# A decoder layer: weight sums one step sooner, LN3 rounded from the sum in PSUM, silu whole for the last two tiles, and two orders changed

## The chip, the cores and the metric

One Trainium2 chip, of which this kernel uses one core. The metric is the device time of one execution in microseconds. The profile's own span is somewhat shorter than that time, since it leaves out what lies around the program.

## The reference: what is computed

B = 8 sequences of S = 100 rows with D = 512 columns go through a gated linear scan, an attention over a context of T = 722 rows, and a feed-forward block with I = 2048 inner columns whose weights and rows are quantised. Each is preceded by a layer norm and added to its input:

```
x = x + attn(layernorm(x));  x = x + xattn(layernorm(x), ctx, ctx, mask);  x = x + ffn(layernorm(x))
attn:  g, v, d = x Wg' + bg, x Wv' + bv, x Wd' + bd;  h_t = a_t h_(t-1) + sigmoid(g) tanh(v),  a = 0.001 + 0.998 sigmoid(d)
xattn: softmax(mask(q k' / sqrt(D))) v,  q, k, v from Wq, Wk, Wv
weight_quant(w): s = 1 / clip(mean|w|, 1e-5);            clip(round(w s), -1, 1) / s
act_quant(x):    s = 127 / clip(max|x| of the row, 1e-5); clip(round(x s), -128, 127) / s
ffn:   gate = silu(act_quant(x) weight_quant(w_gate)');  up = ...w_up;  act_quant(gate * up) weight_quant(w_down)'
```

## The kernel before, in words

The order of every engine is written out by hand; engines meet through semaphores, and each engine runs its own list strictly in order. The 800 rows of x lie in NT = 7 tiles: six of 128 rows, and tile SMALL = 3 of 32. Examples (sequences) are numbered b = 0 to 7, tiles f (or t) = 0 to 6.

First stage, steps j = 0 to 7: half of the rows (j < 4, then j >= 4) times a block of 128 columns. TensorE makes three products for a step, i = 0, 1, 2 (`sru`), into banks 0 to 2 for even and 3 to 5 for odd j; ScalarE takes their tanh (`sru_tanh`, after the scan of step j - 1); VectorE makes the scan (`sru_scan`); TensorE transposes it back (`turn_scan`) and VectorE adds it to x1 (`add_scan`). Between them lie the transposes of the normalised rows (`turn_rows` on TensorE, `rows_hi` on ScalarE, `rows_lo` on VectorE), the high and low parts of the weights (`weights_hi` on ScalarE, `weights_lo` on POOL), and the mean of |w| of the feed-forward weights. Of the latter ScalarE sums chunks as listed in `ABS_AT` (step: [(matrix, chunk), ...], run at the end of that step's part), VectorE sums one chunk, TensorE adds over partitions (`weight_total(0)` at step 3, between two transposes, into bank 5), VectorE makes the scale (`weight_scale(0)`, behind the scan of step 2) and rounds the weights (`weight_round`, as in `ROUND_AT`). Since bank 5 is also that of the third product of odd steps, `sru(3, 2, 3)` waits for the first step of `weight_scale(0)`.

Then attention per example b: scores in two halves (`scores(b, hf)`), softmax, `turn_p`, `pv`, `scale_y`, `turn_y`, and the product with Wv per tile (`xv(t)`). From example 3 on, the context is split into high parts (ScalarE: `cols_hi` makes ctxT_hi, `ctx_rows_hi` makes ctx_hi) and low parts (POOL: `cols_lo` at line 571, `rows_lo` at line 580; one piece, line 1770, on VectorE). VectorE makes the low part of q (`q_lo`, line 1521). The function `both(b, f)` on each engine is the list of a stage: attention of example b and feed-forward of tile f = b - 2.

The feed-forward of a tile: VectorE adds x1 to the attention's result (`ln3_sum`), makes mean and variance, POOL makes rstd (`ln3_rstd`), VectorE normalises into a PSUM bank (`ln3_norm`), finds the largest magnitude and rounds to int16 q3i (`ln3_round`). TensorE turns q3i (`turn_q3`), VectorE copies it to h3T (`copy_q3`). `gate_up(f, c)` makes four chunks of 512 columns of gate and of up, in banks 2 and 4, or 3 and 5. ScalarE takes tanh of half the gate, VectorE multiplies (tanh + 1) by the gate and by up, and takes the row maxima (`hidden`, `hidden_max`); the hidden row is rounded to hqi, turned (`turn_hid`), copied to hidT and multiplied by w_down (`down`); `result` adds x2 and SP stores it. The small tile handles its four chunks in four groups of 32 partitions (`gate_up_small`, `hidden_small`, `down_small`, `sum_groups`). For the last two tiles ScalarE copies up to SBUF (`copy_up`) and POOL multiplies (`BY_POOL`), with the last chunk of tile 6 on VectorE.

Of the kernel before, what the change touches and what calls it, by code (L numbers as in the profile page):

```python
# [15 lines left out]
P = 128  # L16
# [5 lines left out]
def decoder_layer(nc, x, ctx_rows, ctx_cols, mask, WgT, bg, WvT, bv, WdT, bd, Wq, Wk, WxvT,  # L22
# [31 lines left out]
    ABS_AT = {1: [(0, 0), (0, 1)], 2: [(0, 3), (1, 0), (1, 1)], 3: [(1, 2), (1, 3)]}  # L54
# [6 lines left out]
    with ExitStack() as ctx:  # L61
# [254 lines left out]
        x2_ready = sem("x2_ready")  # L316
        ln3_step = sem("ln3_step")
# [27 lines left out]
        passed = sem("passed")  # L345

        LN3 = 9
# [40 lines left out]
        def h3_bank(f):  # L388

            return bank[0] if f == NT - 1 else bank[2]  # L390
# [230 lines left out]
        def _(pe):  # L621
# [240 lines left out]
            def gate_up(f, c, halfway=None):  # L862
# [23 lines left out]
            def gate_up_small():  # L886

                f, n = SMALL, ROWS[SMALL]
                pe.wait_ge(h3T_ready, f + 1)
                for i, (w, done) in enumerate(((w_gate, gate_mm), (w_up, up_mm))):  # L890
# [30 lines left out]
            def turn_hid(f, half, to):  # L921
                n = ROWS[f]

                pe.wait_ge(*((hqi_ready_a, f - NT + 3) if half == 1 and f >= NT - 2 else (hqi_ready, f + 1)))
# [34 lines left out]
            def both(b, f):  # L959
# [108 lines left out]
        def _(act):  # L1068
# [135 lines left out]

            def copy_up(n):
# [16 lines left out]
            def copy_hid(f, half, at):  # L1222
                act.wait_ge(hid_turned, 2 * f + half + 1)
                n = ROWS[f]
                if half == 0 and f > 0:
# [23 lines left out]
            def both(b, f):  # L1249
# [9 lines left out]
                if b < B - 2:  # L1259
                    q_hi(b + 2)  # L1260
                cols_hi(b + 1, 1)
                for c in range(1 if f == SMALL else NC):
                    tanh_gate(f, c, f % 2)
                if f == SMALL:
                    scale_y(b)
# [3 lines left out]
                    cols_hi(b + 2, 0)  # L1269
# [43 lines left out]
            q_hi(4)  # L1313
            cols_hi(3, 1)
# [23 lines left out]
            copy_hid(f, 1, psT)  # L1338
# [5 lines left out]
        def _(dve):  # L1344
# [220 lines left out]
            def ln3_sum(f, par):  # L1565
                n = P
                dve.wait_ge(xv_mm, f + 1)
                dve.tensor_tensor(x2_of(f)[0:n, :], psY[0:n, :], x1[0:n, f, :], ALU.add).then_inc(x2_ready, 1)

            def ln3_mean(f, par):  # L1570
                n, n0 = P, LN3 * f
                dve.wait_ge(x2_ready, f + 1)
                dve.bn_stats(stats[0:n, 0, :], x2_of(f)[0:n, :]).then_inc(ln3_step, 1)
# [4 lines left out]
            def ln3_quant(f, par):  # L1578
                ln3_norm(f, par)
                ln3_round(f, par)  # L1580

            def ln3_norm(f, par):
                n, n0 = P, LN3 * f
                h3 = h3_bank(f)
                if f == 0:

                    dve.wait_ge(PT_hi_ready, 9)
                dve.wait_ge(rstd3_ready, f + 1)
                dve.tensor_scalar(h3[0:n, :], x2_of(f)[0:n, :], mv[0:n, 0, 0:1], rstd[0:n, 0:1],
                                  ALU.subtract, ALU.mult).then_inc(ln3_step, 1)  # L1590

            def ln3_round(f, par):
                n, n0 = P, LN3 * f
                h3 = h3_bank(f)
# [349 lines left out]
```

## Time and profile before

| | us |
|---|---|
| median of 3 runs | 289.34 (289.21 to 291.02) |
| the profiled execution | 289.0 |
| its span in the profile | 286.9 |
| TensorE busy | 272.3 |
| VectorE busy | 216.1 |
| ScalarE busy | 148.9 |
| POOL busy | 101.1 |

A busy share is an average over stages. The granted TensorE clock was full throughout. A wait in a row, in brackets at its end, is the idle time of that engine ahead of the row's first instruction, and who ended it. Times in rows are microseconds from the start of the span.

### The profile page before, as it was taken

How to read it: one execution, taken by the hardware profiler on the slowest of the kernel's cores; microseconds unless marked ns; L12 is line 12 of the kernel's file. 1: busy time of each engine (PE TensorE's matmuls, PEld its weight loads, DVE VectorE, ACT ScalarE, POOL GpSimd, SP SyncE). 2: the span in 40 equal slices, each digit the busy share in tenths (PEclk: the TensorE clock that was granted, in tenths of full speed). 3: DMA queues.
4: the chain of work that ended last, by engine and by line, in shares of the span. 5: the costliest groups of instructions: out<-in, count | busy, mean ns of one | idle time of the engine just before them, and what ended most of it. 6: DMA issues, size and time to landing. Idle time of an engine off the chain costs nothing.

```text
span 286.9 us, 4110 instructions
## 1 busy us (share of the span) xinstructions
PE 272.3 (95%) x1469; PEld 196.8 (69%) x1480; DVE 216.1 (75%) x467; ACT 148.9 (52%) x235; POOL 101.1 (35%) x74
## 2 busy tenths in 40 slices
PE   6999998999999999999998999999999799999985
PEld 6689997999997694547455558658657447654444
DVE  2777898988976795604899796988795888647992
ACT  1557199920784433323455744853726733615661
POOL 1107650003002000005404882684393890824530
PEclk9999999999999999999999999999999999999999
DMA  6999991069069962538443226343538110000002
GB/s 240 391 370 418 319 409 57 1 237 347 3 206 335 368 243 60 185 112 280 158 165 103 42 100 226 86 142 119 190 106 266 43 49 0 0 11 28 0 1 75
DMA packets 23410, 46.57 MB, mean 162 GB/s; under 512 B 1354, under 2 KB 9802, under 8 KB 22366
## 3 DMA queue, kind: packets, MB, share of 16 engines
q1 hardware_dynamic: 23390, 46.31, 46.7%
q8 instruction: 12, 0.20, 0.3%
q14 instruction: 8, 0.07, 0.1%
HBM read 44.66 MB, written 1.64 MB: 161 GB/s over the span
## 4 chain that ended last, share of the span: by engine, by line
PE 60%; DVE 18%; POOL 6%; ACT 6%; DMA 5%; issue 3%; SPq 2%; ACTq 0%; DVEq 0%
PE bank L882 10%; PE bank L627 8%; PE bank L629 7%; PE bank L628 7%; PE bank L826 5%; DMA w_raw<-in_WdT 5%; PE psS L792 4%; PE psS L627 3%; PE psS L629 3%; PE psS L628 3%; POOL ctx_lo L580 3%; POOL ctxT_lo L571 2%; PE bank L942 2%; DVE hst L1357 2%; PE bank L956 1%
## 5 line engine op out<-in xcount | busy, mean ns | idle before, releaser
L571 POOL TENSOR_TENSOR ctxT_lo<-ctxT_raw,ctxT_hi 128x1448 fp32r<-128x1448 f32 (+1 forms) x10 | 33.3, 3329 | 57.3 <-ACT ctxT_hi L1148 57.3
L580 POOL TENSOR_TENSOR ctx_lo<-ctx_raw,ctx_hi 128x1536 fp32r<-128x1536 f32 (+2 forms) x14 | 34.1, 2458 | 12.5 <-ACT ctx_hi L1155 12.5
L1203 ACT ACTIVATE tt<-bank,col 128x512 f32<-128x512 f32 x23 | 15.8, 687 | 21.6 <-PE bank L882 18.3
L882 PE MATMUL bank<-w_up,h3T 128*128 128x512 bf16 x86 | 22.6, 379 | 0.1
L882 PE MATMUL bank<-w_gate,h3T 128*128 128x512 bf16 x84 | 22.1, 379 | 0.6 <-DVE hid L1635 0.4
L627 PE MATMUL bank<-hT_hi,w_lo 128*128 128x384 f32 (+1 forms) x64 | 22.5, 352 | 0.0
L629 PE MATMUL bank<-hT_hi,w_hi 128*128 128x384 f32 (+1 forms) x64 | 22.0, 344 | 0.0
L628 PE MATMUL bank<-hT_lo,w_hi 128*128 128x384 f32 (+1 forms) x64 | 21.9, 342 | 0.0
L556 POOL TENSOR_SCALAR veps<-mv 128x3 f32<-128x3 f32 (+1 forms) x4 | 2.1, 520 | 51.5 <-DVE mv L1350 51.5
L1187 ACT ACTIVATE ys<-bank,col 100x512 f32<-100x512 f32 x8 | 5.5, 686 | 25.8 <-PE bank L629 19.8
L564 POOL TENSOR_TENSOR w_lo<-w_raw,w_hi 128x512 fp32r<-128x512 f32 x9 | 12.4, 1406 | 17.6 <-ACT w_hi L1088 17.6
L942 PE MATMUL bank<-w_down,hidT 128*128 128x512 bf16 x75 | 17.5, 379 | 1.1 <-ACT hidT L1230 0.9
L1148 ACT ACTIVATE ctxT_hi<-ctxT_raw 128x1448 fp32r<-128x1448 f32 (+1 forms) x10 | 14.1, 1407 | 5.2 <-DMA ctxT_raw<-in_ctx_cols 5.2
L882 PEld LDWEIGHTS bank<-w_gate,h3T 128*128 128x128 bf16 x88 | 8.2, 97 | 11.7 <-DVE hid L1635 1.6
L882 PEld LDWEIGHTS bank<-w_up,h3T 128*128 128x128 bf16 x88 | 8.6, 98 | 10.2
L627 PE MATMUL psS<-ctxT_hi,qs_lo 128*100 128x362 f32 (+1 forms) x40 | 14.5, 363 | 0.8 <-POOL ctxT_lo L571 0.8
L1535 DVE TENSOR_TENSOR yT_lo<-bank,yT_hi 128x400 fp32r<-128x400 f32 (+6 forms) x14 | 5.9, 419 | 12.0 <-ACT yT_hi L1194 12.0
L1155 ACT ACTIVATE ctx_hi<-ctx_raw 128x1536 fp32r<-128x1536 f32 (+2 forms) x15 | 14.9, 1059 | 0.0
L942 PEld LDWEIGHTS bank<-w_down,hidT 128*128 128x128 bf16 x80 | 7.5, 98 | 8.8 <-issue 1.2
L1348 DVE BATCH_NORM_STATS2 stats<-x 128x6 f32<-128x512 f32 (+1 forms) x14 | 9.3, 666 | 5.5 <-DMA x<-in_x 5.4
L628 PE MATMUL psS<-ctxT_lo,qs_hi 128*100 128x362 f32 (+1 forms) x40 | 13.1, 327 | 0.0
L629 PE MATMUL psS<-ctxT_hi,qs_hi 128*100 128x362 f32 (+1 forms) x40 | 13.1, 327 | 0.0
(232 smaller groups left out, 761.8 us busy)
## 6 DMA issues: line engine op xcount, KB each, us to landing
ctx_raw<-in_ctx_rows SPq DMA_DIRECT2D x7, 1280.0 KB
ctxT_raw<-in_ctx_cols SPq DMA_DIRECT2D x7, 724.0 KB, 4.6
ctxT_raw<-in_ctx_cols SPq DMA_DIRECT2D x7, 720.0 KB, 8.8
raw<-in_w_gateT SPq DMA_DIRECT2D x1, 4096.0 KB, 20.4
raw<-in_w_downT SPq DMA_DIRECT2D x1, 4096.0 KB, 15.0
w_down<-in_w_upT SPq DMA_DIRECT2D x2, 1024.0 KB, 20.5
raw_rest<-in_w_upT SPq DMA_DIRECT2D x2, 1024.0 KB, 24.6
x<-in_x SPq DMA_DIRECT2D x2, 768.0 KB, 8.0
```

The costliest lines, as they stand in the source:

```text
L564: pool.tensor_tensor(w_lo[:, i, :, cols_of(e)], w_raw[:, i, :, cols_of(e)], as_f32(w_hi[:, i, :, cols_of(e)]), ALU.subtract).then_inc(w_re ...
L571: pool.tensor_tensor(ctxT_lo[:, :, t0:t1], ctxT_raw[:, :, t0:t1], as_f32(ctxT_hi[:, :, t0:t1]), ALU.subtract).then_inc(ctxT_ready[hf], 1)
L580: pool.tensor_tensor(ctx_lo[par][0:r, j0:j1, :], ctx_raw[par][0:r, j0:j1, :], as_f32(ctx_hi[0:r, j0:j1, :]), ALU.subtract).then_inc(ctx_re ...
L627: pe.matmul(dst, w_lo, x_hi, start=start, stop=False)
L628: pe.matmul(dst, w_hi, x_lo, start=False, stop=False)
L629: return pe.matmul(dst, w_hi, x_hi, start=False, stop=stop)
L826: mm = pe.matmul(psY[0:S, :], PT_whole[0:r, j, :], ctx_whole[b][0:r, j, :], start=(j == 0), stop=(j == TT - 1))
L882: mm = pe.matmul(gu_bank(f, c)[i][0:n, :], h3T[f % 2][:, k, 0:n], w[:, k, c * 512:(c + 1) * 512], start=(k == 0), stop=(k == KD - 1))
L942: mm = pe.matmul(to[0:n, :], hidT[:, i, 0:n], w_down[:, i, :], start=(i == 0), stop=(i == KI - 1))
L1148: act.activation(ctxT_hi[:, :, t0:t1], ctxT_raw[:, :, t0:t1], ACT.Copy).then_inc(ctxT_hi_ready[hf], 1)
L1155: act.activation(ctx_hi[0:r, j0:j1, :], ctx_raw[b % 2][0:r, j0:j1, :], ACT.Copy).then_inc(ctx_hi_ready, 1)
L1203: act.activation(tt[c % 2][:, :], gu_bank(f, c)[0], ACT.Tanh, scale=sg[par]).then_inc(t_ready, NC if f == SMALL else 1)
```

## The change

1. `ABS_AT`: ScalarE sums gate chunk 0 at step 0 instead of 1 and gate chunk 3 at step 1 instead of 2 (chunk 2 stays on VectorE); the sums of the other matrices keep their steps.
2. LN3: `ln3_sum` writes x2 to a PSUM bank (`x2_bank`) and takes the row maximum with it; the minimum is taken from there, and the largest magnitude is max(top - mean, mean - low). Rounding uses the sum, the mean and 127 over this reach; rstd enters only in the factors behind it. ScalarE copies x2 from PSUM to SBUF (`copy_x2`), after q3i is made and, from tile 2 on, after f - 1 results are made, and `gate_up(f, 0)` waits for that copy.
3. For tiles 5 and 6 ScalarE takes silu of the gate whole, straight to the hidden row (`silu_gate`), with a spare silu ahead of them; VectorE's gate products there go. Tile 5's hidden row is rounded whole by VectorE.
4. Orders: in stage 6 (tile 4) the scores run whole before `turn_q3`. In the small tile's stage ctxT_hi of example 7 is made before scale_y. At the end `gate_up(6, 3)` comes after the transposes of tile 5's hidden row, and two of tile 5's down products between the halves of tile 6's.

```diff
-    ABS_AT = {1: [(0, 0), (0, 1)], 2: [(0, 3), (1, 0), (1, 1)], 3: [(1, 2), (1, 3)]}
+    ABS_AT = {0: [(0, 0)], 1: [(0, 1), (0, 3)], 2: [(1, 0), (1, 1)], 3: [(1, 2), (1, 3)]}
...
-        def h3_bank(f):
-            return bank[0] if f == NT - 1 else bank[2]
+        def x2_bank(f):
+            return bank[0] if f == NT - 1 else bank[4] if f == 0 else bank[2]
...  TensorE
                 if c == 0:
                     pe.wait_ge(h3T_ready, f + 1)
+                    pe.wait_ge(x2_copied, f + 1)
...
-                scores(b + 1, 0, 0, KD - 1)
-                turn_q3(f, True)
-                scores(b + 1, 0, KD - 1, KD)
                 if f - 1 == SMALL:
+                    scores(b + 1, 0)
+                    turn_q3(f, True)
                     sum_groups(bank[3])
+                else:
+                    scores(b + 1, 0, 0, KD - 1)
+                    turn_q3(f, True)
+                    scores(b + 1, 0, KD - 1, KD)
...
-            for c in range(NC):
+            for c in range(NC - 1):
                 gate_up(last, c)
             turn_hid(f, 0, psY)
             turn_hid(f, 1, psT)
+            gate_up(last, NC - 1)
             pe.wait_ge(up_copied, 6)
-            down(f, bank[4])
+            down(f, bank[4], 0, KI - 2)
             turn_hid(last, 0, bank[3])
+            down(f, bank[4], KI - 2, KI)
             turn_hid(last, 1, psT)
...  ScalarE
+            def silu_gate(f, c, par):
+                n = ROWS[f]
+                if c == 0:
+                    act.wait_ge(sg_ready, f + 1)
+                if f == NT - 1 and c == 0:
+                    act.wait_ge(s_mm[1], B)
+                act.wait_ge(gate_mm, NC * f + c + 1)
+                act.activation((hid_last if f == NT - 1 else hid)[0:n, c * 512:(c + 1) * 512], gu_bank(f, c)[0][0:n, :], ACT.Silu,
+                               scale=sg[par][0:n, :]).then_inc(pg_ready, 1)
+            def copy_x2(f):
+                act.wait_ge(q3_ready, f + 1)
+                if f >= 2:
+                    act.wait_ge(res_ready, f - 1)
+                act.activation(x2_of(f)[:, :], x2_bank(f), ACT.Copy).then_inc(x2_copied, 1)
...
                 if b < B - 2:
                     q_hi(b + 2)
+                copy_x2(f)
                 cols_hi(b + 1, 1)
                 for c in range(1 if f == SMALL else NC):
                     tanh_gate(f, c, f % 2)
                 if f == SMALL:
+                    cols_hi(b + 2, 0)
                     scale_y(b)
                     round_small()
                     y_hi(b)
                     copy_hid_small(bank[3])
-                    cols_hi(b + 2, 0)
...
+            copy_x2(f)
             scale_y(b)
             y_hi(b)
+            act.activation(spare[:, :], eps[:, :], ACT.Silu).then_inc(passed_a, 1)
             for c in range(NC):
-                tanh_gate(f, c, f % 2)
+                if c == NC - 1:
+                    copy_x2(last)
+                silu_gate(f, c, f % 2)
                 copy_up(c)
             for c in range(NC - 1):
-                tanh_gate(last, c, last % 2)
+                silu_gate(last, c, last % 2)
                 copy_up(NC + c)
-            round_second(f, hid)
-            tanh_gate(last, NC - 1, last % 2)
             copy_hid(f, 0, psY)
+            silu_gate(last, NC - 1, last % 2)
             copy_hid(f, 1, psT)
...  VectorE
-                dve.tensor_tensor(x2_of(f)[0:n, :], psY[0:n, :], x1[0:n, f, :], ALU.add).then_inc(x2_ready, 1)
+                dve.tensor_tensor_reduce(out=x2_bank(f)[0:n, :], in0=psY[0:n, :], in1=x1[0:n, f, :], scale=1.0, scalar=-3e38,
+                                         op0=ALU.add, op1=ALU.max, accum_out=top[0:n, :]).then_inc(x2_ready, 1)
...
-            def ln3_norm(f, par):
+            def ln3_reach(f, par):
                 n, n0 = P, LN3 * f
...
-                dve.wait_ge(rstd3_ready, f + 1)
-                dve.tensor_scalar(h3[0:n, :], x2_of(f)[0:n, :], mv[0:n, 0, 0:1], rstd[0:n, 0:1],
-                                  ALU.subtract, ALU.mult).then_inc(ln3_step, 1)
+                dve.tensor_reduce(low[0:n, :], x2_bank(f)[0:n, :], AX.X, ALU.min).then_inc(ln3_step, 1)
+                dve.wait_ge(mv3_ready, f + 1)
+                dve.tensor_scalar(above[0:n, :], top[0:n, :], mv[0:n, 0, 0:1], CLIP_EPS * LN_EPS ** 0.5,
+                                  ALU.subtract, ALU.max).then_inc(ln3_step, 1)
+                dve.wait_ge(ln3_step, n0 + 2)
+                dve.tensor_scalar(below[0:n, :], low[0:n, :], mv[0:n, 0, 0:1], -1.0, ALU.subtract, ALU.mult).then_inc(ln3_step, 1)
+                dve.wait_ge(ln3_step, n0 + 4)
+                dve.tensor_scalar(am[0:n, :], above[0:n, :], below[0:n, :], None, ALU.max).then_inc(ln3_step, 1)
...
-                dve.tensor_scalar(q3i[0:n, :], h3[0:n, :], s127[0:n, :], None, ALU.mult).then_inc(q3_ready, 1)
-                dve.tensor_scalar(fac[0:n, :], am[0:n, :], 1.0 / 127.0, None, ALU.mult).then_inc(ln3_step, 1)
+                dve.tensor_scalar(q3i[0:n, :], x2_bank(f)[0:n, :], mv[0:n, 0, 0:1], s127[0:n, :], ALU.subtract, ALU.mult).then_inc(q3_ready, 1)
+                dve.wait_ge(rstd3_ready, f + 1)
+                dve.tensor_scalar(fac[0:n, :], am[0:n, :], rstd[0:n, 0:1], 1.0 / 127.0, ALU.mult, ALU.mult).then_inc(ln3_step, 1)
...
-            last_gate(f, 0)
-            ln3_norm(last, last % 2)
-            last_gate(f, 1)
-            ln3_round(last, last % 2)
+            ln3_quant(last, last % 2)
             copy_q3(last)
-            last_gate(f, 2)
-            last_max(0)
-            last_gate(f, 3)
-            last_max(1)
-            last_gate(last, 0)
-            last_max(2)
-            last_max(3)
-            hidden_scale(f, f % 2)
-            round_first(f, hid)
-            down_scale(f, f % 2)
-            last_gate(last, 1)
-            last_gate(last, 2)
+            for i in range(NC):
+                last_max(i)
+            quant_hidden(f, f % 2)
             last_max(4)
-            last_gate(last, 3)
             last_max(5)
```

## Rows read from the trace of the kernel before

**Rows 1.** The page, busy time, share and instructions of each engine

```profile
PE 272.3 (95%) x1469; PEld 196.8 (69%) x1480; DVE 216.1 (75%) x467; ACT 148.9 (52%) x235; POOL 101.1 (35%) x74
```

**Rows 2.** Waits of TensorE: who for whom, us in total, times, longest

```profile
PE bank L859 <- DVE q3i L1608: 2.2, 2, 1.8
```

**Rows 3.** The issue of the gate weights' load on SP, and its landing

```profile
L469 SPq DMA_DIRECT2D raw<-in_w_gateT x1: 639/639/639, 14.1 to 14.1; - x1
...
DMA to landing us min/median/max: 20.4/20.4/20.4
```

**Rows 4.** Timeline, first stage (start us, us, instruction, idle before it)

```profile
34.62 0.58 ACT L1099 ACTIVATE tg<-bank,bias 128x384 f32<-128x384 f32 x1 [5.99 <-DVE scanT L1399]
...
36.34 0.29 DVE L1364 TENSOR_TENSOR hT_lo<-bank,hT_hi 128x128 fp32r<-128x128 f32 x1 [1.76 <-ACT hT_hi L1073]
...
40.12 1.93 ACT L1110 ACTIVATE w_gate<-raw 128x2048 bf16<-128x2048 f32 x1
...
46.70 0.39 PE L714 MATMUL bank<-wsum,ones 128*128 128x4 f32 x2 [1.41 <-ACT w_gate L1110]
...
47.13 0.16 DVE L1427 TENSOR_REDUCE wtot<-bank 128x1 f32<-128x4 f32 x1 [0.38 <-PE bank L714]
...
47.43 0.41 PE L627 MATMUL bank<-hT_hi,w_lo 128*128 128x384 f32 x1
```

**Rows 5.** Small tile's stage: timeline, and two lines' durations (ns min/median/max)

```profile
L580 POOL TENSOR_TENSOR ctx_lo<-ctx_raw,ctx_hi x2: 2387/2942/3497, 206.2 to 209.7; 128x1536 fp32r<-128x1536 f32 x1, 128x1024 fp32r<-128x1024 f32 x1
...
209.89 2.73 DVE L1770 TENSOR_TENSOR ctx_lo<-ctx_raw,ctx_hi 82x512 fp32r<-82x512 f32 x1
...
212.02 3.75 POOL L571 TENSOR_TENSOR ctxT_lo<-ctxT_raw,ctxT_hi 128x1440 fp32r<-128x1440 f32 x1
...
216.97 0.55 DVE L1521 TENSOR_TENSOR qs_lo<-qT,qs_hi 128x400 fp32r<-128x400 f32 x1
...
218.57 0.51 PE L627 MATMUL bank<-wx_hi,yT_lo 128*128 128x512 f32 x1
...
L1521 DVE TENSOR_TENSOR qs_lo<-qT,qs_hi x5: 553/567/2871, 122.1 to 217.0; 128x400 fp32r<-128x400 f32 x5
```

**Rows 6.** Timeline of tile 4's LN3 and its first gate product

```profile
224.81 0.82 DVE L1589 TENSOR_SCALAR bank<-x,mv,rstd 128x512 f32<-128x512 f32 x1 [0.64 <-POOL rstd L588]
...
226.97 0.75 DVE L1608 TENSOR_SCALAR q3i<-bank,col 128x512 int16<-128x512 f32 x1
...
228.77 0.75 DVE L1748 SCALAR_TENSOR_TENSOR res<-bank,col,x_far 128x512 f32<-128x512 f32 x1
...
229.40 1.02 PE L882 MATMUL bank<-w_gate,h3T 128*128 128x512 bf16 x4
```

**Rows 7.** Groups of VectorE by line and shape: count, busy, mean ns, idle before

```profile
L1547 DVE CUSTOM_DVE_ANT_0 sm<-psS,maskbias 100x362 f32<-100x362 f32 x8 | 4.2, 527 | 1.0 <-PE psS L792 0.6 <-PE psS L629 0.4
...
L1596 DVE TENSOR_REDUCE col<-bank 128x1 f32<-128x512 f32 x6 | 4.1, 691 | 0.2
...
L1589 DVE TENSOR_SCALAR bank<-x,mv,rstd 128x512 f32<-128x512 f32 x5 | 4.1, 814 | 1.9 <-POOL rstd L588 1.6
...
L1547 DVE DVE_READ_ACCUMULATOR2_ANT col<- 100x1 f32 x16 | 1.3, 82 | 0.0
```

**Rows 8.** Timeline of the last row's maximum, copy and down product

```profile
276.81 0.67 DVE L1882 TENSOR_REDUCE col<-hid_last 128x1 f32<-128x512 f32 x1
...
280.32 0.69 DVE L1890 TENSOR_SCALAR hidT<-bank 128x1024 bf16<-128x1024 int16 x1 [0.38 <-PE bank L930]
...
280.61 3.65 PE L956 MATMUL bank<-w_down,hidT 128*128 128x256 bf16 x32 [0.33 <-ACT hidT L1230]
```

**Rows 9.** Timeline of ScalarE: the table load, tile 5's first tanh and copy

```profile
0.72 1.28 ACT L1082 ACT_TABLE_LOAD   x1 [0.72 <-PEq L1934]
...
260.51 0.69 ACT L1203 ACTIVATE tt<-bank,col 128x512 f32<-128x512 f32 x1 [4.66 <-PE bank L882]
261.39 0.60 ACT L1213 ACTIVATE ups<-bank 128x512 f32<-128x512 f32 x1 [0.19 <-PE bank L882]
```

More of the change, by code:

```diff
@@ L89, in decoder_layer @@
         eps = sb("eps", [P, 1], F32)
+        spare = sb("spare", [P, 1], F32)
         minus_half = sb("minus_half", [P, B], F32)
@@ L93, in decoder_layer @@
         am, ra, s127, fac, cf0, hm, ha, hr, hsc = (col[:, i:i + 1] for i in range(5, 14))
+        top, low, above, below = (col[:, i:i + 1] for i in range(28, 32))
         sg, cf, fo = ([col[:, i:i + 1], col[:, i + 1:i + 2]] for i in (14, 16, 18))
@@ L316, in decoder_layer @@
         x2_ready = sem("x2_ready")
+        x2_copied = sem("x2_copied")
         ln3_step = sem("ln3_step")
@@ L345, in decoder_layer @@
         passed = sem("passed")
-        LN3 = 9
+        passed_a = sem("passed_a")
+        LN3 = 10
         IN_THREE = (0, NT - 2, NT - 1)
@@ L889, in gate_up_small @@
                 pe.wait_ge(h3T_ready, f + 1)
+                pe.wait_ge(x2_copied, f + 1)
                 for i, (w, done) in enumerate(((w_gate, gate_mm), (w_up, up_mm))):
@@ L922, in turn_hid @@
                 n = ROWS[f]
-                pe.wait_ge(*((hqi_ready_a, f - NT + 3) if half == 1 and f >= NT - 2 else (hqi_ready, f + 1)))
+                pe.wait_ge(*((hqi_ready_a, 1) if half == 1 and f == NT - 1 else (hqi_ready, f + 1)))
                 if half == 1 and f < NT - 2:
@@ L1224, in copy_hid @@
                 n = ROWS[f]
-                if half == 0 and f > 0:
+                if half == 0 and 0 < f < NT - 1:
                     act.wait_ge(down_mm, f)
@@ L1313, in _ @@
             q_hi(4)
+            copy_x2(0)
             cols_hi(3, 1)
@@ L1612, in ln3_round @@
+                if f >= NT - 2:
+                    dve.tensor_scalar(sg[par][0:n, :], fac[0:n, :], winv[0:n, 0:1], None, ALU.mult).then_inc(sg_ready, 1)
+                    dve.tensor_scalar(cf[par][0:n, :], fac[0:n, :], winv[0:n, 1:2], None, ALU.mult).then_inc(ln3_step, 2)
+                    return
                 dve.tensor_scalar(sg[par][0:n, :], fac[0:n, :], winv[0:n, 0:1], 0.5, ALU.mult, ALU.mult).then_inc(sg_ready, 1)
                 dve.tensor_scalar(cf0[0:n, :], fac[0:n, :], gu_inv[0:n, 0:1], 0.5, ALU.mult, ALU.mult).then_inc(ln3_step, 1)
-                dve.wait_ge(ln3_step, n0 + 8)
+                dve.wait_ge(ln3_step, n0 + 9)
@@ L1678, in hidden_max @@
                                   apply_absolute_value=True).then_inc(hq_step, 1)
-            def last_gate(f, c):
-                n = ROWS[f]
-                dve.wait_ge(t_ready, NC * f + c + 1)
-                if f == NT - 1 and c == 0:
-                    dve.wait_ge(s_mm[1], B)
-                dve.scalar_tensor_tensor((hid_last if f == NT - 1 else hid)[0:n, c * 512:(c + 1) * 512], tt[c % 2][0:n, :], 1.0,
-                                         gu_bank(f, c)[0][0:n, :], ALU.add, ALU.mult).then_inc(pg_ready, 1)
             def last_max(i):
@@ L1712, in hidden_scale @@
                 dve.wait_ge(hq_step, n0 + 3)
-                if last:
-                    dve.wait_ge(hqi_ready_a, 1)
                 if f == SMALL + 1:
@@ L1747, in result @@
                 dve.wait_ge(stored[par], 16 * (f // 2 + 1))
+                dve.wait_ge(x2_copied, f + 1)
                 dve.scalar_tensor_tensor(res[par][0:n, :], at[0:n, :], fo[par][0:n, :], x2_of(f)[0:n, :], ALU.mult, ALU.add).then_inc(res_ready, 1)
@@ L1893, in _ @@
             dve.wait_ge(stored[last % 2], 16 * (last // 2 + 1))
+            dve.wait_ge(x2_copied, last + 1)
             for half in range(2):
```

21 lines of the change are left out of this document (7 added, 14 removed).

## Prediction

> **What bounds the kernel now.** I read the page first: TensorE is busy for 95% of the span [rows 1], so only moments in which it stands still, or work taken off its path, can change the time. Then the waits of TensorE: the largest is that of the transposes of the rounded LN3 rows (line 859) for VectorE, 2.2 us in two places [rows 2]. Another is at the sum of the gate weights (line 714), 1.41 us behind ScalarE [rows 4]. The LN3 part and the earlier weight sums bear on these two. Then the timeline at both places and at the end, where VectorE's work on the last hidden rows is what TensorE waits for. The question at each is what comes last once the named wait is gone.
>
> **Weight sums one step sooner: +1.3 us.** ScalarE's order becomes: tanh of block 0, weights of block 2, the sum of gate chunk 0, tanh of block 1. The gate weights are issued at 14.1 and land 20.4 later, at 34.5 [rows 3]. ScalarE stands still for 5.99 us before 34.62, where scan 0 lets it start the tanh of block 1 [rows 4]. The new sum waits for the landing, so it can use none of that hole; it starts at 34.5, ahead of the tanh, and holds ScalarE for 1.9 (a sum took 1.93, [rows 4]). The tanh moves from 34.62 to 36.4, by 1.8. VectorE waited 1.76 for ScalarE before 36.34 [rows 4], so its queue from there (low parts of tiles 3 and 4, two normalisations, its own chunk sum, scan 1) moves by the same 1.8; the tanh of block 2 needs scan 1, and scan 2 needs that tanh. Behind scan 2 stands the first step of the weight scale (line 1427), at 47.13 after 0.38 of waiting for TensorE [rows 4]; it moves to 47.13 - 0.38 + 1.8, about 48.5. TensorE no longer waits 1.41 at the sum, but loses about 0.7 ahead of it (the transposes of tile 6 wait for the late normalisation) and 0.1 at a scan, and could start the third product of block 3 some 0.55 before the 47.43 of [rows 4]. But that product writes bank 5, where the weight total lies, and line 671 makes it wait for line 1427: 48.5 + 0.16 + 0.1, about 48.75, which is 1.3 later than 47.43. The ends: -0.55 if VectorE were in time, +1.8 if nothing absorbs. I take +1.3, as each link is a row or an order in the code. It stays: behind this, all engines are late together. SP's load of w_down waits for a rounding on VectorE and moves with it, and the example loads wait for TensorE.
>
> **LN3: the new chain.** From the start of the normalisation to that of the rounding it was 226.97 - 224.81 = 2.16 [rows 6]: 0.84 for the normalisation, 0.73 for the maximum, and 0.6 for three operations on one column, 0.2 each. The new stretch starts with the minimum (0.69 as the maximum, [rows 7]) and its hand-over, 0.73, and then has four column operations in a row (one more lies beside the minimum), two of them with a second operand: 1.6 in all. So q3i comes 0.55 sooner, and where rstd was late, by that too. The sum now also takes a maximum and writes PSUM; no row shows that. The nearest is the softmax row of the same kind, 0.53 for 362 columns and 0.08 for reading the maximum: scaled to 512 columns 0.77. Ends: 0.69 (plain reduction) and 0.9 (the 0.81 of an operation that writes PSUM, and 0.08) [rows 7]. It was 0.69 + hand-over, so I take 0.06 more where it is on the path. The statistics now read PSUM, which no row shows either: 0, between -0.1 and +0.1, the spread of the operations of this size [rows 7]. The copy of x2 to SBUF is new on ScalarE, 0.6 (a copy of this size, [rows 9]) for each of seven tiles. Queued behind it is one ctxT_hi; its reader POOL is still at the rows of ctx, which hides it; with POOL free it would be 0.5 each.
>
> For tiles 0, 1, 2 and 5 TensorE comes to the transpose after q3i is ready as it is: 0. Tile 3 waited 0.4 (2.2 - 1.8, [rows 2]); this goes, but TensorE then meets the end of POOL's ctxT_lo at 212.02 + 3.75 = 215.8 [rows 5], as before: 0.
>
> **The small tile's new order: 0, narrowly.** ctxT_hi of example 7 is made before scale_y, so POOL's next ctxT_lo (3.75 less the 0.5 that line 1770 held it, 3.25) follows at once, from 215.8 to 219.1. VectorE's q_lo at 216.97 [rows 5] would meet it. That line takes 0.55 to 0.57 mostly, and 2.87 once [rows 5]. Line 1770, an operation of the same kind, came at 209.89, just after POOL began its second piece at 209.7, took 2.73, and ended 0.55 after that piece [rows 5]. So it waits until the POOL instruction under way is over. The Trainium skill, page "SBUF — State Buffer", section "Who interferes with whom", has the rule: a VectorE instruction with two SBUF inputs and a GpSimd one that reads SBUF exclude each other for the whole instruction, and who starts first keeps the other out. By that rule the trace agrees, with its 2.87 and 2.73. What decides is line 1770. With tile 3 turned 0.45 sooner, the scores end sooner and it comes at 209.45, before the boundary; it goes in at 209.7 and is done at 210.3 instead of 212.6. The small tile's hidden row and q_lo move up by 1.9, q_lo to 215.05, and it slips in at the boundary of 215.8. I take that: 0. The other way is rival (a).
>
> **Tile 4: -0.4 us.** Here TensorE waited 1.8 [rows 2]. Without POOL's late rstd the new stretch starts at 224.1, so the rounding starts at 225.7 and q3i is ready at 226.5. The scores run whole from 224.3 to 226.3, the transpose follows at 226.55, the group sum ends at 227.7: gate_up could start 1.7 sooner than its 229.40 [rows 6]. A new wait takes the place: gate_up waits for copy_x2(4), this waits for three results, and result(2) stands on VectorE behind copy_q3(4), as the small stage stores none. From rounding to result(2) it is 228.77 - 226.97 = 1.8 [rows 6], so result(2) runs from 227.5 to 228.3, the copy to 228.9, and gate_up starts at 229.0. Ends: -1.7 without that wait, 0 if result(2) comes later.
>
> **The last two tiles: -0.25 us.** ScalarE makes silu whole, and VectorE loses eight gate products, so POOL's products for tile 5 no longer wait for them. By my count hqi of tile 5 is then ready at 271.8, when TensorE has done three chunks of tile 6 (272.0), and the transposes follow without a stop. The last chunk's hidden row is then complete 0.6 sooner, and the maximum that stood at 276.81 [rows 8] moves to 276.2, and with it the turn of the last row. Two down products (0.43) now stand between its halves, in place of a wait of 0.3, so down_last starts at 280.15 instead of 280.61 [rows 8]. And result(5) can only run behind those two, so VectorE's copy of the second half (280.32 and 0.69, [rows 8]) ends at 281.2, 0.2 after TensorE asks for it. In sum -0.25; ends -0.7 (hqi sooner, no stop) and +0.3. Silu as such has no row: between a copy (0.60) and tanh (0.69) [rows 9], I take tanh's. Its table is loaded at the spare activation; a load took 1.28, and ScalarE has 4.66 us without work there [rows 9]: 0, and 1.3 without that cover. The skill's page "ScalarE: Activation LUTs", section "What ACT_TABLE_LOAD costs", puts a switch at 2.66 us with the drain; an estimate by that page is 0 too, as 2.66 fits into the 4.66.
>
> **Sum.** 1.3 - 0.4 - 0.25 + 0.1 (the longer sum at tiles 5 and 6) = +0.75. The profiled execution took 289.0 (span 286.9, 2.1 around it), so 289.75; the median of the runs shown is 289.34, 0.3 above it, so I say 290.0. That is no change that can be told: a measurement here tells about 1%, 2.9 us.
>
> **Rivals.** (a) Slower: q_lo is held. If line 1770 comes after 209.7 (a margin of 0.25 us), q_lo waits until 219.1 + 0.5, y_lo behind it, and xv(4) starts at 219.9 instead of the 218.57 of [rows 5]. Tile 4 is late by that 1.3: 291.3. For it: the margin is small and POOL's ends are rough. Against: the wait of tile 3 surely shrinks. It passes 1% only if the gate weights also land some 0.9 later, as each microsecond of that is one more in the first term.
> (b) Faster: the weight sums pay. If the weights land before 32.6, the sum lies in the hole and TensorE gains 0.55: 288.1. The DMA's times can vary, and a chain of six links can have slack that I don't see. Against: the landing is a row.
> (c) Clearly faster: (b), and copy_x2(4) doesn't bind (-1.3 more), and the end gives 0.7: 286.3.
> (d) The change doesn't do what it says: silu and copies don't share a table, so that loads of 1.28 [rows 9] come between them, on an engine with some 0.2 idle between operations; or the new sums cost far more. 293 and beyond.
>
> **How the numbers follow.** Forecast 0.48 (289.0 to 290.8), (a) 0.18, (b) 0.21, (c) 0.06, (d) 0.07. From 287.6 to 291.6 lie the first three nearly whole, about 0.84. Faster by over 1% (below 286.4) is (c), 0.06; slower by over 1% (above 292.2) is (d) and a little of (a), 0.08.
>
> **What would show it.** First term: a gate sum on ScalarE at 34.5, the tanh of block 1 near 36.4, no wait at line 714, but one ahead of the third product of block 3 behind the weight scale. Small stage: line 1770 under 1 us and q_lo in front of POOL's ctxT_lo; q_lo of over 2 us would be (a). Tile 4: gate_up behind ScalarE's copy of x2. End: down_last half a microsecond sooner, with a small stop in its middle. I would be wrong most through the landing of the gate weights and through slack between the two weight totals.

## The result, and the profile after

| | us | ratio to before, 95% interval |
|---|---|---|
| before | 289.21, median of 15 (288.96 to 291.55) | |
| after | 291.29, median of 15 (290.01 to 291.95) | 1.0058 (1.0046 to 1.0071) |
| profiled execution after | 291.95, span 290.1 | |

The change makes the kernel 2.1 us slower (1.7 by the ratio). I had forecast +0.75 on the profiled execution and said 290.0. One thing is needed to read the times: in 13 of the 15 runs after, the mean granted clock was 0.994, and in the other two it was 1.000, with 290.44 and 290.01. So the two executions with a full clock are where I forecast them, and most executions are not of that kind.

The page after begins so (busy time of the engines; the first row answers to [rows 1]):

```profile
span 290.1 us, 4134 instructions
PE 274.6 (95%) x1468; PEld 199.2 (69%) x1480; DVE 207.9 (72%) x471; ACT 153.3 (53%) x243; POOL 102.0 (35%) x74
```

VectorE lost 8.2 us of work, ScalarE gained 4.4, and TensorE, whose work I had taken as unchanged, is busy 2.3 us longer. Of the waits of TensorE (total, times, longest) the 2.2 at the turn of the rounded rows [rows 2] is gone, and two new ones are the largest, but for one of 2.2 at the very start that is the same in both:

```profile
PE bank L631 <- DVE wtot L1462: 1.9, 1, 1.9
PE bank L887 <- ACT x L1232: 1.2, 1, 1.2
```

Now the first stage, where [rows 4] are of before. ScalarE takes the new sum when the weights have landed (at 34.7; [rows 3] gave 34.5), and the tanh of block 1 comes behind it:

```profile
34.77 1.91 ACT L1121 ACTIVATE w_gate<-raw 128x2048 bf16<-128x2048 f32 x1 [5.65 <-DMA raw<-in_w_gateT]
...
36.69 0.56 ACT L1110 ACTIVATE tg<-bank,bias 128x384 f32<-128x384 f32 x1
```

Scan 2 and the first step of the weight scale on VectorE:

```profile
47.81 0.96 DVE L1434 TENSOR_TENSOR_SCAN scanT<-td,tg 128x384 f32<-128x384 f32 x1
48.69 0.13 DVE L1462 TENSOR_REDUCE wtot<-bank 128x1 f32<-128x4 f32 x1
```

TensorE at the same place:

```profile
46.31 0.28 PE L718 MATMUL bank<-wsum,ones 128*128 128x4 f32 x2
46.55 0.52 PE L696 MATMUL bank<-ident,scanT 128*128 128x128 f32 x3
48.97 0.66 PE L631 MATMUL bank<-hT_hi,w_lo 128*128 128x384 f32 x1 [1.90 <-DVE wtot L1462]
49.42 0.52 PE L632 MATMUL bank<-hT_lo,w_hi 128*128 128x384 f32 x1
49.74 0.52 PE L633 MATMUL bank<-hT_hi,w_hi 128*128 128x384 f32 x1
50.06 0.52 PE L631 MATMUL bank<-hT_hi,w_lo 128*128 128x384 f32 x1
...
52.30 0.38 PE L632 MATMUL bank<-hT_lo,w_hi 128*128 128x384 f32 x1
52.52 0.34 PE L633 MATMUL bank<-hT_hi,w_hi 128*128 128x384 f32 x1
52.70 0.49 PE L696 MATMUL bank<-ident,scanT 128*128 128x128 f32 x3
```

The same products before, behind the 47.43 of [rows 4]:

```profile
47.68 0.33 PE L628 MATMUL bank<-hT_lo,w_hi 128*128 128x384 f32 x1
47.86 0.33 PE L629 MATMUL bank<-hT_hi,w_hi 128*128 128x384 f32 x1
...
49.59 0.49 PE L692 MATMUL bank<-ident,scanT 128*128 128x128 f32 x3
```

The wait is where I put it and starts the third product at 48.97 (forecast 48.75; before 47.43, [rows 4]). What I had not seen is behind it: after, the matmuls start 0.32 apart from 49.42 up to 52.30; before, the same twelve instructions start 0.17 to 0.18 apart. By 52.70, at the turn of the scan, TensorE is 3.1 late (before, that turn starts at 49.59), twice the 1.54 by which the product starts late. The stretches of 2 us after (for each engine the busy time and the count of its instructions, in the order PE, PEld, DVE, ACT, POOL, then PEclk, the granted clock) say why:

```profile
46.00:48.00 2.00, 1.07 (x8) 0.81 (x8) 1.49 (x5) 2.00 (x3) 0.00 (x0) 1.00 0.00 0
48.00:50.00 2.00, 1.03 (x3) 1.06 (x4) 1.90 (x7) 2.00 (x3) 0.00 (x0) 0.74 0.02 4
50.00:52.00 2.00, 2.00 (x8) 2.00 (x8) 1.97 (x3) 1.59 (x4) 0.00 (x0) 0.50 0.00 0
52.00:54.00 2.00, 2.00 (x13) 1.96 (x12) 1.97 (x3) 1.10 (x2) 0.00 (x0) 0.91 0.00 0
```

The clock is 0.50 between 50 and 52, that is 1.2 of 2.4 GHz; before, every one of these stretches has 1.00, as this one:

```profile
50.00:52.00 2.00, 2.00 (x12) 1.98 (x12) 1.94 (x3) 2.00 (x6) 0.00 (x0) 1.00 0.00 0
```

The Trainium skill ("TensorE: Matmul & The Clock Gate", section "What's actually happening") gives 1.2 GHz for the idle state of the engine's clock and 2.4 GHz for the busy one. The trace agrees with both levels: one product of 384 columns per 0.32 us at the lower, per 0.17 at the upper.

The stage of tile 4, answering to [rows 6]. VectorE's sum, statistics, minimum, and rounding:

```profile
225.32 0.70 DVE L1604 CUSTOM_DVE_ANT_0 bank<-bank,x 128x512 f32<-128x512 f32 x1 [1.93 <-PE bank L633]
225.94 0.14 DVE L1604 DVE_READ_ACCUMULATOR2_ANT col<- 128x1 f32 x1
226.11 0.70 DVE L1610 BATCH_NORM_STATS2 stats<-bank 128x6 f32<-128x512 f32 x1
...
227.85 0.68 DVE L1623 TENSOR_REDUCE col<-bank 128x1 f32<-128x512 f32 x1
...
229.45 0.81 DVE L1643 TENSOR_SCALAR q3i<-bank,mv,col 128x512 int16<-128x512 f32 x1
```

ScalarE's copy of x2, and TensorE's gate_up behind it:

```profile
232.08 0.60 ACT L1232 ACTIVATE x<-bank 128x512 f32<-128x512 f32 x1 [1.32 <-DVE res L1778]
```

```profile
232.82 1.02 PE L887 MATMUL bank<-w_gate,h3T 128*128 128x512 bf16 x4 [1.20 <-ACT x L1232]
```

From the minimum to the rounding it is 1.60, against 2.16 from normalisation to rounding before, and the new wait is the one behind three results. The sum started 3.69 later than before (225.32 for 221.63) and gate_up(4) only 3.42 later (232.82 for 229.40): 0.3 gained. In the small tile's stage POOL's two pieces and the column parts, and VectorE's piece and q_lo, answering to [rows 5]:

```profile
209.84 6.35 POOL L584 TENSOR_TENSOR ctx_lo<-ctx_raw,ctx_hi 128x1536 fp32r<-128x1536 f32 x2 [0.79 <-ACT ctx_hi L1166]
216.14 6.89 POOL L575 TENSOR_TENSOR ctxT_lo<-ctxT_raw,ctxT_hi 128x1440 fp32r<-128x1440 f32 x2
```

```profile
213.02 0.89 DVE L1800 TENSOR_TENSOR ctx_lo<-ctx_raw,ctx_hi 82x512 fp32r<-82x512 f32 x1
...
218.94 0.93 DVE L1556 TENSOR_TENSOR qs_lo<-qT,qs_hi 128x400 fp32r<-128x400 f32 x1
```

A POOL row here stands for two instructions; the second of each starts at 213.3 and 219.4. The piece comes at 213.02, just ahead of the first of these boundaries, and takes 0.89 and not 2.73. q_lo comes at 218.94, ahead of the second, and takes 0.93, ending at 219.87, where POOL would have held it till 223.0 had it come later. Neither is held by a whole POOL instruction. At the end TensorE:

```profile
282.11 0.62 PE L936 MATMUL bank<-ident_b,hqi 128*128 128x128 bf16 x8 [0.70 <-DVE hqi L1762]
282.78 0.38 PE L948 MATMUL bank<-w_down,hidT 128*128 128x512 bf16 x1
283.00 0.61 PE L936 MATMUL bank<-ident_b,hqi 128*128 128x128 bf16 x8
283.51 3.89 PE L962 MATMUL bank<-w_down,hidT 128*128 128x256 bf16 x32
```

The first product of gate_up(5) and the last result on VectorE, after:

```profile
263.25 0.81 PE L887 MATMUL bank<-w_gate,h3T 128*128 128x512 bf16 x3
287.44 0.48 DVE L1915 SCALAR_TENSOR_TENSOR res<-bank,col,x 128x256 f32<-128x256 f32 x1 [1.17 <-PE bank L962]
```

And before:

```profile
259.62 0.81 PE L882 MATMUL bank<-w_gate,h3T 128*128 128x512 bf16 x3
284.31 0.48 DVE L1897 SCALAR_TENSOR_TENSOR res<-bank,col,x 128x256 f32<-128x256 f32 x1 [1.16 <-PE bank L956]
```

The last result starts 3.13 later than before, where gate_up(5) was 3.63 later: the last two tiles gain 0.5.

### The profile page after: what moved, and what is told of

It reads as the page before. It is cut to its first block, busy times and chain, and to the rows that moved or that the text cites. A ratio compares the mean times of both kernels' runs of the same rounds, so it can differ in the third digit from the quotient of the medians.

```text
span 290.1 us, 4134 instructions
## 1 busy us (share of the span) xinstructions
PE 274.6 (95%) x1468; PEld 199.2 (69%) x1480; DVE 207.9 (72%) x471; ACT 153.3 (53%) x243; POOL 102.0 (35%) x74
## 4 chain that ended last, share of the span: by engine, by line
PE 40%; DVE 10%; POOL 4%; issue 4%; DMA 4%; ACT 3%; DVEq 0%; ACTq 0%
PE bank L887 11%; PE bank L631 4%; DMA wx_raw<-in_WxvT 4%; PE bank L633 4%; PE bank L632 4%; PE bank L830 3%; POOL ctx_lo L584 3%; PE bank L948 2%; PE psS L796 2%; PE psS L631 2%; PE psS L632 2%; PE psS L633 2%; PE bank L936 1%; PE psS L887 1%; POOL ctxT_lo L575 1%
## 5 line engine op out<-in xcount | busy, mean ns | idle before, releaser
L631 PE MATMUL bank<-hT_hi,w_lo 128*128 128x384 f32 (+1 forms) x64 | 23.3, 364 | 1.9 <-DVE wtot L1462 1.9
L633 PE MATMUL bank<-hT_hi,w_hi 128*128 128x384 f32 (+1 forms) x64 | 22.6, 352 | 0.0
L632 PE MATMUL bank<-hT_lo,w_hi 128*128 128x384 f32 (+1 forms) x64 | 22.5, 352 | 0.0
L1214 ACT ACTIVATE tt<-bank,col 128x512 f32<-128x512 f32 x17 | 11.6, 684 | 13.4 <-PE bank L887 12.7
L631 PEld LDWEIGHTS bank<-hT_hi,w_lo 128*128 128x128 f32 x64 | 12.6, 196 | 2.1 <-issue 2.1
L1399 DVE TENSOR_TENSOR hT_lo<-bank,hT_hi 128x512 fp32r<-128x512 f32 (+1 forms) x14 | 8.6, 628 | 7.3 <-ACT hT_hi L1084 7.3
L1670 DVE SCALAR_TENSOR_TENSOR hid<-tt,bank 128x512 f32<-128x512 f32 x16 | 10.9, 682 | 3.7 <-ACT tt L1214 3.7
L590 POOL TENSOR_TENSOR veps<-mv,eps 128x1 f32<-128x1 f32 x7 | 1.3, 190 | 34.6 <-DVE mv L1613 34.6
```

The source lines that it names most:

```text
L631: pe.matmul(dst, w_lo, x_hi, start=start, stop=False)
L632: pe.matmul(dst, w_hi, x_lo, start=False, stop=False)
L633: return pe.matmul(dst, w_hi, x_hi, start=False, stop=stop)
L1214: act.activation(tt[c % 2][:, :], gu_bank(f, c)[0], ACT.Tanh, scale=sg[par]).then_inc(t_ready, NC if f == SMALL else 1)
L1670: dve.scalar_tensor_tensor(hc, tt[c % 2][0:n, :], 1.0, gu_bank(f, c)[0][0:n, :], ALU.add, ALU.mult).then_inc(pg_ready, 1)
```

## The experiments

Theory 1 after the result: the earlier weight sums are the whole loss, by a wait of TensorE that is 0.5 longer and 1.5 later, and by the clock that falls in it; the rest of the change gains a little. The rivals put the loss on LN3, on silu, or on the wait alone, with the clock as a bystander. All ratios below are to before, measured on the same chip as the kernel; the experiments ran on three chips, so kernels are compared by these ratios.

**The sums as before** (all else changed):

```diff
-    ABS_AT = {0: [(0, 0)], 1: [(0, 1), (0, 3)], 2: ...
+    ABS_AT = {1: [(0, 0), (0, 1)], 2: [(0, 3), (1, 0), (1, 1)], 3: ...
```

> The changed kernel with the weight sums at their old steps; nothing else undone. Theory 1 (the loss lies in the first stage: 1.5 us of waiting for the weight scale, and half clock for some 3 us behind it): the third product of block 3 is back near 47.4, the granted clock is full, and what is left is the gain of the other parts: 0.4 at tile 4 and 0.5 at the end, so 288.2 to 288.8 against 289.2 before. Theory 2 (the loss comes from LN3, the copies of x2 or the silu): still 290 or more.

288.53, ratio 0.9971 (0.9959 to 0.9983), granted clock 1.000. The rest of the change gains 0.8 us, and the sums cost all of the loss and more: 2.5 by the ratios.

**The sums alone, in the kernel before:** the opposite edit.

> The kernel before with the earlier weight sums alone. Theory 1: TensorE waits 1.9 us for the weight scale at 49.0 and runs the next products at half clock in most executions, so 290.5 where the clock stays full and up to 292.3 where it does not. Theory 2: within 0.3 of before, 289.2.

291.23, ratio 1.0061 (1.0034 to 1.0088). Three of its seven runs had the full clock, 290.17 to 290.49; four had 0.994, 291.23 to 292.4. TensorE in its profile, one of the latter:

```profile
48.25 0.66 PE L627 MATMUL bank<-hT_hi,w_lo 128*128 128x384 f32 x1 [1.91 <-DVE wtot L1427]
48.71 0.52 PE L628 MATMUL bank<-hT_lo,w_hi 128*128 128x384 f32 x1
```

The same wait makes the same two kinds of run, 1.7 apart on average (290.3 and 292.0), without anything of LN3 or silu.

**The wait removed:** the weight scale, all of its steps, ahead of scan 2; early sums kept.

```diff
+                if j == 2:
+                    weight_scale(0)
                 sru_scan(j)
                 if j == 2:
-                    weight_scale(0)
                     add_scan(0)
```

> The changed kernel with the gate's weight scale on VectorE ahead of scan 2 instead of behind it, so that the third product of block 3 need not wait for that scan. Theory 1: that product starts at 47.0, TensorE waits less than 0.3 there and some 0.5 at the next scan's transposes, the clock stays full, and the time is 288.5 to 289.3. If the lateness of VectorE's queue as such costs TensorE the 1.3 us (rival 1b), the time is 290 with a full clock.

288.70, ratio 0.9966 (0.9949 to 0.9983), clock 1.000. The third product starts at 45.97 without a wait. So the early sums are harmless here once that product need not wait for a scale that stands behind scan 2. They gain nothing either: the product is 1.0 earlier than with the old sums (46.94), but TensorE then meets the late scans,

```profile
48.86 0.52 PE L696 MATMUL bank<-ident,scanT 128*128 128x128 f32 x3 [0.56 <-DVE x L1454]
...
70.98 0.66 PE L696 MATMUL bank<-ident,scanT 128*128 128x128 f32 x4 [0.19 <-DVE scanT L1441]
```

and at the first product of the next matrix, at 80.12, it stands where it does with the old sums (80.18). This profile is a kind one: the gate weights landed at 33.7 here, 1.0 sooner than after, and the product's start at 45.97 has that in it.

**The wait kept, TensorE busy in it:** ten products whose result nobody reads, before the wait.

```diff
+                    pe.wait_ge(tanh_ready, 3 * (j - 1) + 1)
+                    for _ in range(10):
+                        pe.matmul(bank[0][:, 0:HALF[0]], w_hi[...], hT_hi[0][:, 0, :], ...)
                     sru(j, 2, 3)
```

> The changed kernel with ten idle products of 384 columns on TensorE, into a bank that is rewritten later, in the time in which it waits for the weight scale. The wait itself stays: the third product of block 3 starts at 49.0 as in the changed kernel. Theory 1 with the clock as its second part: the products behind it are at full clock in all executions and the time is 289.9 to 290.2, 1.3 less than the changed kernel. If the half clock has nothing to do with the standing still: 291.3 and half clock as before.

289.73, ratio 1.0009 (0.9996 to 1.0021), clock 1.000 in all 11 runs. TensorE, and the stretches:

```profile
46.50 1.99 PE L744 MATMUL psS<-hT_hi,w_hi 128*128 128x384 f32 x10
48.65 0.41 PE L631 MATMUL bank<-hT_hi,w_lo 128*128 128x384 f32 x1 [0.16 <-DVE wtot L1465]
48.90 0.34 PE L632 MATMUL bank<-hT_lo,w_hi 128*128 128x384 f32 x1
```

```profile
48.00:50.00 2.00, 1.84 (x11) 1.55 (x10) 1.90 (x8) 2.00 (x3) 0.00 (x0) 1.00 0.02 4
50.00:52.00 2.00, 2.00 (x14) 1.96 (x13) 1.97 (x4) 2.00 (x6) 0.00 (x0) 1.00 0.00 0
```

The useful work still starts 1.7 later than with the old sums (48.65 for 46.94), and more work is done, yet the kernel is 1.6 faster than after (1.4 by the ratios). That is the clock's share, but for up to 0.3 of it, by which the product starts sooner here than after (the weights landed at 34.4 for 34.7). What is left over the old sums, 1.2, is the share of the late start.

**The new wait of tile 4 relaxed** (from here on every kernel has the sums as before, unless said). Its buffer was last used by tile 0, so the copy needs result(0), and not result(2):

```diff
-                    act.wait_ge(res_ready, f - 1)
+                    act.wait_ge(res_ready, 1 if f == SMALL + 1 else f - 1)
```

> The kernel with all parts of the change but the earlier weight sums (288.53, 0.9971 of before), and ScalarE's copy of x2 for tile 4 now waits for the first result alone, the one that its buffer needs, instead of three. There TensorE waited 1.2 us at gate_up(4) behind that copy, and the copy 1.3 us behind result(2). Theory 1, this wait is on the path: the copy starts at about 227.0 instead of 228.4, gate_up(4) at about 228.0 (behind the group sums) instead of 229.1, the end is earlier by 0.7 to 1.1, so 287.4 to 287.8, ratio about 0.994. Rival, the stage of tile 4 has another late engine (the low parts of the context on POOL) and gives it back: gate_up(4) moves, the end doesn't, 288.3 to 288.6.

287.22, ratio 0.9931 (0.9919 to 0.9942), 1.2 less than with the wait (0.9971). ScalarE copies at 227.04, and gate_up(4) follows the group sums directly:

```profile
226.92 1.08 PE L925 MATMUL bank<-hid,sel 128*128 128x512 f32 x2
227.84 1.03 PE L887 MATMUL bank<-w_gate,h3T 128*128 128x512 bf16 x4
```

The wait that the change added was worth more than the change had gained in that place.

**The small tile's order undone** (ctxT_hi of example 7 again after the copy of the hidden row).

> The same kernel (all but the earlier sums, 288.53) with the small tile's order as before: the high part of the columns of example 7 is made after the hidden row's copy instead of ahead of scale_y. Theory 1, the order is worth nothing: ScalarE makes it at about 219.2 instead of 213.0, POOL's low part ends at about 224.0, TensorE's next scores start at 224.3 as they do with the new order, where they wait for VectorE's low part of the softmax instead. 288.4 to 288.7, and q_lo takes 0.6 in both. Rival, the new order carries the gain of this stage: the scores start 0.4 or more later, 288.9 to 289.1.

288.62, ratio 0.9984 (0.9971 to 0.9997). The interval touches that of 0.9971, so the times do not tell the two apart; the trace shows no loss: from the first scores of this stage (206.15; 205.89 with the new order) to down_last (280.05; 279.79) the distance is the same to 0.01. The order is worth nothing. q_lo takes 1.08 there, and so is not held either.

**The gate chunk first:** gate_up(6, 3) ahead of the turns of tile 5, and its silu ahead of their copy.

```diff
-            for c in range(NC - 1):
+            for c in range(NC):
                 gate_up(last, c)
             turn_hid(f, 0, psY)
             turn_hid(f, 1, psT)
-            gate_up(last, NC - 1)
```

> The same kernel (all but the earlier sums) with gate_up(6, 3) again ahead of the transposes of tile 5's hidden row, and on ScalarE its silu ahead of the copy of those transposes. The two down products between the halves stay. Theory 1, the gain of the end is from silu and from the fewer products on VectorE, not from this order: the last chunk's product on VectorE comes at 273.9 instead of 274.8 and the last maximum at 275.1 instead of 276.0; TensorE then is held by its own down products of tile 5 (a stop of 0.3 ahead of them), the first turn of the last row comes at about 278.0 instead of 278.4: 0.2 to 0.5 earlier, 288.0 to 288.3. Rival, the order makes the gain: the stop of TensorE ahead of the down products comes back and with it 0.3 to 0.4 us, 288.8 to 288.9.

288.14, ratio 0.9961 (0.9949 to 0.9973): 0.3 less, within both intervals. From gate_up(5) to the last result it is 24.03 (24.18 with the changed order, 24.69 before), so the gain of the end does not come from that order.

**Without the spare silu:**

```diff
-            act.activation(spare[:, :], eps[:, :], ACT.Silu).then_inc(passed_a, 1)
```

> The same kernel (all but the earlier sums) without the spare silu of one column ahead of the last two tiles. The function's table is then loaded ahead of the first real silu. Theory 1, the load (1.28 us) stands in front of that silu but in the 3 us in which ScalarE waits for TensorE anyway only if it is issued ahead of the wait; if it comes after it, silu(5, 0) ends at about 262.4 instead of 261.1, and ScalarE, which has 0.4 free per chunk of 1.73, catches up over three chunks: TensorE waits once for 0.2 to 0.6, so 288.6 to 289.1. Rival, the load is issued ahead of the wait: no change, 288.4 to 288.6, and the spare silu covers nothing.

288.86, ratio 0.9986 (0.9978 to 0.9995), 0.4 more, with intervals that just overlap. ScalarE loads the table after the wait, not in it, and TensorE's third chunk starts 0.28 later than it could:

```profile
260.74 1.28 ACT L1224 ACT_TABLE_LOAD   x1 [4.66 <-PE bank L887]
262.03 0.69 ACT L1224 ACTIVATE hid<-bank,col 128x512 f32<-128x512 f32 x1
```

**The version that combines them:** old sums, relaxed wait, gate chunk first; then the same with early sums and the scale ahead of scan 2; then with the down products of tile 5 whole.

> The two gains together: all parts of the change but the earlier weight sums, the copy of x2 for tile 4 behind the first result alone, and gate_up(6, 3) with its silu ahead of the turn of tile 5. Theory 1, they lie at different places and add: in the traces the first was worth 1.25 (span 285.1 for 286.3) and the second 0.15, so 286.9 to 287.2, ratio 0.992. Rival, the second is within the spread and comes to nothing: 287.2 to 287.4.

286.67, ratio 0.9909 (0.9892 to 0.9926): by the ratios 2.6 us faster than before and 4.3 than after.

> The same, and the earlier weight sums back in, with the first step of the weight scale ahead of scan 2, so that the third product of block 3 needn't wait for it. Theory 1: TensorE starts that product at 46.0 instead of 47.0, but meets the later scan 2 (0.56 at the turn of scan 2, and smaller stops), so that nothing is left of it by the attention: 286.9 to 287.4, the same as without. Rival, the earlier sums pay once their wait is gone: 286.3 to 286.8.

287.02, ratio 0.9917 (0.9898 to 0.9935). The third product started at 46.96 (not the 46.0 I expected; 47.31 without the early sums), but at 80 TensorE is 0.56 later than without them, and gate_up(4) 0.66 (228.80 for 228.14). The early sums don't pay even without their wait. The profiles show where the time goes. The weights landed at 34.8 here and at 33.7 in the earlier profile with the scale ahead, so everything up to 80 is 1.0 later than there. At the turn of scan 2 TensorE stops for 0.54 and is then 0.37 behind the kernel without the early sums (49.85 for 49.48); a stop of 0.19 at 71.98 makes that 0.56. Whether the early sums cost or gain a few tenths is thus set by the landing of the load.

> As the first of this call, but with the 16 down products of tile 5 whole, ahead of both turns of tile 6's last row. Theory 1: with the gate ahead, the last row is rounded (277.7) before the 14 products are done (278.3), so that the two products between the halves fill the stop in which ScalarE copies the first half; without them there the first turn comes 0.43 later and the last products with it: 287.2 to 287.6. Rival, the copy of the first half sets their start in both: the same as the first of this call.

286.99, ratio 0.9918 (0.9901 to 0.9935). Down_last starts at 278.84 and not 278.46, as theory 1 has it, but then runs without the small stop in its middle (3.65 for 3.89), so little of the 0.4 is left: 0.14 in the traces, 0.3 by the ratios, whose intervals overlap.

```profile
277.45 1.06 PE L936 MATMUL bank<-ident_b,hqi 128*128 128x128 bf16 x16
278.84 3.65 PE L962 MATMUL bank<-w_down,hidT 128*128 128x256 bf16 x32 [0.33 <-ACT hidT L1257]
```

## Why the prediction was right, and where it was not

The median, 291.29, lies inside the 287.6 to 291.6 to which I gave 0.84, and it is a change of under 1%, as I said. But it is 1.3 above my number and outside the narrower 289.0 to 290.8 of the forecast itself. It is the very number of rival (a), 291.3, whose mechanism did not happen; that it still falls into the wide range is in part luck. The difference of 1.3 comes mainly from one cause, which the prediction does not mention, the clock; the errors of the other terms are a few tenths each and partly cancel.

**Weight sums, +1.3: the mechanism was right, the size was not.** Every link came within 0.3 of what was written: sum at 34.77 (34.5), tanh at 36.69 (36.4), no wait at the weight total, the first step of the scale at 48.69 (48.5), product at 48.97 (48.75). The term that failed is the sentence that prices the wait by its lateness alone. "It stays: behind this, all engines are late together" holds for the 1.3, which is 1.2 in the run with TensorE kept busy. But the standstill of 1.9 us also had a price of its own, because the products behind it ran at the lower clock. Between runs of one kernel at mean clock 1.000 and 0.994 it is 1.1 (after) and 1.7 (the sums alone); against the run with TensorE kept busy it is 1.4 to 1.6, of which up to 0.3 is the earlier start. In the trace it takes 3.73 from the first of these products to the turn of the scan (48.97 to 52.70), and 2.16 before (from the 47.43 of [rows 4] to 49.59), 1.57 more. The prediction has no term for the clock, and gives no reason for that. The nearest row was the 1.41 of [rows 4], a standstill at the same place with a full clock in the profile. It was not a bound: in 4 of the 64 runs of before that were measured beside the experiments the mean clock was 0.994 too, and they took 290.8 to 291.1, the other 60 at most 289.8; and 4 of the 15 runs in the table above took 290.98 to 291.55 (their clock is not on record). Where in those runs the clock fell is not known. An upper end for this term needed twelve products at twice their spacing, 2 us, on top of the 1.8.

**LN3: right.** 1.60 for the new chain as written, 0.70 and 0.14 for the sum with its maximum; the statistics start 0.79 after the sum, 0.06 more than the 0.73 before, as forecast; they take 0.70 and the copy 0.60. The rounding takes 0.81 for 0.75, which I had not counted. The waits at the turns went.

**Small tile, 0: right, by the mechanism given.** Line 1770 (now 1800) came ahead of the boundary and went in at it: it took 0.89, and q_lo 0.93. Rival (a) did not happen; its place was real, its margin held. What I had also ascribed to the order is nothing: with it undone the time is the same.

**Tile 4, -0.4: right, nearly.** The wait behind result(2) took the place of the old one, and 0.3 was left. Relaxing it gave 1.2 more (1.27 in the trace, gate_up(4) at 227.84 for 229.11), together 1.5, near the end of -1.7 that I had given for this place without that wait.

**The last two tiles, -0.25: too small.** It was -0.5. I took 0.6 for the last maximum's move; relative to gate_up(5) it moved 0.74, from 17.19 to 16.45 behind it. Silu costs what tanh does (0.69) and the table load lay in cover; without the cover it was 0.4, not the 1.3 that I put as the price, as ScalarE catches up between chunks. The Trainium skill ("ScalarE: Activation LUTs", "What ACT_TABLE_LOAD costs") puts a switch at 2.66 us with the drain. Here the load starts 0.02 after the end of the activation ahead of it (259.51 for 258.99 and 0.50, after), and the next function starts 1.29 to 1.30 after the load does; page and measurement differ, and the measurement decides.

**Not forecast, +0.4.** In the stage of tile 0, q_lo on VectorE takes 3.23 beside POOL's column part; it was 2.87 before [rows 5]. Both wait for a transfer of the context that landed 9.2 after its issue for 8.8, and TensorE's third chunk waited 0.74 for VectorE instead of 0.38. With the old sums it was 8.9, 2.97 and 0.48. Whether the later stage or chance in the DMA makes that I have not settled.

**Rivals.** (a) is told above. Of (d) the first half did not happen: one load of a table stands at the spare silu, none between the silus and copies. Its second half, new sums that cost far more than their wait, happened in small: they cost 2.5 where the sum has 1.3, but the time stays below the 293 of (d). (b) and (c) needed weights that land before 32.6; they landed at 34.7, and at 33.7 to 34.8 in the other profiles with early sums, so neither was tested. The traces speak against much of a gain: with the old sums the product starts 0.49 earlier than before (46.94), and TensorE keeps that to 80 (80.18 for 80.67), but ahead of the attention ScalarE waits for a load of weights that took 10.9 and not 10.5, and at 112 only 0.10 is left (112.02 for 112.12):

```profile
112.02 1.91 ACT L1331 ACTIVATE wx_hi<-wx_raw 128x2048 fp32r<-128x2048 f32 x1 [4.80 <-DMA wx_raw<-in_WxvT]
```

Why the load took longer is open; it took 10.4 to 11.0 in the changed kernels, so it may be no more than its spread.

## What to carry to other kernels

A wait of the bounding engine can have two prices: the time it stands, and the time lost behind it if its clock is lower there. Look at the granted clock in the stretches behind the longest standstills, in several runs, before a change makes one longer. The clock here could be kept full by products that nobody reads. A change that shortens a chain should come with a list of what its new waits truly need: here one count too high on a semaphore (three results for one) took 1.2 us. And a gain early in a kernel has to be followed through the next waits for VectorE and for transfers before it is entered in a sum; a late start went through all of them.

## What the hardware showed that I had not expected

- The profiles show TensorE at the lower clock behind a standstill of 1.90 us, and of 1.91 in the kernel with the sums alone. Of the runs without a profile only the mean is known: 0.994 in 13 of 15 and 4 of 7 of these two, and in 1 of 57 of the seven kernels with the sums as before, whose waits at the weight total are 0.59 to 1.20. Length alone does not decide it: TensorE also stood for 1.81 at tile 4 before [rows 2] and for 1.82 there in the kernel with the sums alone, and both profiles show a full clock behind that. What decides is not shown.
- With ten products in that wait the mean was 1.000 in all 11 runs.
- VectorE's operation with two SBUF inputs goes in between two POOL instructions that follow each other without a gap (0.89 when it comes 0.3 ahead of the boundary, against 2.73 when it comes 0.2 behind it). The rule of the Trainium skill's page "SBUF — State Buffer", "Who interferes with whom", agrees: whoever starts first holds the other out until its end. Here VectorE then held POOL out, whose pair of pieces grew from 5.84 to 6.35.
